# Second attention layer: own rows loaded in slot order, their scores copied out by a scan, and the residual sum moved to GpSimd

**Trace summary.** One profiled execution on the slowest core, in us unless ns is written; L12 is line 12 of the kernel. 1 busy time (PEld: TensorE's weight loads), 2 busy tenths in 40 slices (PEclk: granted clock), 3 DMA queues, 4 the chain that ended last, 5 costly groups with the idle time before them and its releaser, 6 DMA issues. The chain is left out here.

```text
span 6255.8 us, 85634 instructions
## 1 busy us (share of the span) xinstructions
PE 4133.4 (66%) x17854; PEld 2728.7 (44%) x17854; DVE 4512.4 (72%) x15647; ACT 2886.4 (46%) x7039; POOL 4319.2 (69%) x3928
## 2 busy tenths in 40 slices
PE   5569776435888866575322258788487777587876
PEld 3347454224666644364211135555254444243443
DVE  8868776875766767697433358888688888587776
ACT  1246365432333326465222258888444444344443
POOL 3767364665777767576888857666777777577775
PEclk8789997557999988798655579989755555688786
DMA  2543346985444438565666658888644444233332
GB/s 72 148 84 67 62 134 142 315 308 122 136 137 133 135 86 242 168 173 150 163 147 139 140 188 338 327 311 327 251 135 140 135 134 126 74 110 106 109 108 64
DMA packets 762286, 998.88 MB, mean 160 GB/s; under 512 B 353701, under 2 KB 561775, under 8 KB 749436
## 3 DMA queue, kind: packets, MB, share of 16 engines
q1 hardware_dynamic: 581916, 647.65, 32.6%
q0 software_dynamic: 180064, 348.06, 20.3%
HBM read 571.34 MB, written 480.27 MB: 168 GB/s over the span
## 5 line engine op out<-in xcount | busy, mean ns | idle before, releaser
L1601 PE MATMUL l_acc<-l_x,l_same 128*128 128x256 f32 x1200 | 411.2, 503 | 583.3 <-DMA l_x<-h_rows,l_at 487.0
L1601 PEld LDWEIGHTS l_acc<-l_x,l_same 128*128 128x128 f32 x1200 | 290.5, 254 | 679.5 <-issue 266.3
L1526 POOL DMA_INDIRECT l_x<-h_rows,l_at x400 | 443.5, 1109 | 131.6 <-issue 118.3
L760 PE MATMUL so_rank<-so_hot,ltri 128*128 128x256 bf16 x800 | 269.2, 336 | 336.7 <-DVE so_hot L658 331.1
L2015 PE MATMUL n_prod<-wg,n_xT 128*128 128x264 f32 x1568 | 489.1, 438 | 0.0
L1912 POOL TENSOR_SCALAR n_h<-n_rec 128x1024 f32<-128x1024 f32 x98 | 271.2, 2768 | 269.9 <-ACT n_rec L1954 269.8
L1536 POOL DMA_INDIRECT a_rows<-l_h,l_at_last x200 | 321.5, 1608 | 60.9 <-issue 59.7
L1689 DVE SCALAR_TENSOR_TENSOR l_square<-l_total 128x256 f32<-128x256 f32 x600 | 219.6, 421 | 191.4 <-ACT l_total L1647 191.4
L1647 ACT ACTIVATE l_total<-l_acc 128x1024 f32<-128x1024 f32 x150 | 153.1, 1021 | 437.9 <-PE l_acc L1601 437.2
L788 POOL DMA_INDIRECT s_sorted<-so_rows,so_at x200 | 204.6, 1023 | 192.3 <-DVE so_at L719 130.8
L2015 PEld LDWEIGHTS n_prod<-wg,n_xT 128*128 128x128 f32 x1568 | 284.4, 202 | 84.2 <-issue 8.5
(11 more groups left out here) (449 smaller groups left out, 14374.4 us busy)
## 6 DMA issues: line engine op xcount, KB each, us to landing
x_rows<-n_rec SPq DMA_DIRECT2D x98, 1056.0 KB
h_rows<-l_h SPq DMA_DIRECT2D x100, 512.0 KB
l_old<-h_rows SPq DMA_DIRECT2D x100, 512.0 KB
n_x<-x_in SPq DMA_DIRECT2D x98, 512.0 KB, 5.4
a_rows<-n_y SPq DMA_DIRECT2D x98, 512.0 KB, 5.1
n_x<-a_rows SPq DMA_DIRECT2D x98, 512.0 KB
x_rows<-n_x SPq DMA_DIRECT2D x98, 512.0 KB
out<-n_y SPq DMA_DIRECT2D x98, 512.0 KB
```

The lines of the kernel that those rows point to most:

```text
L760: pe.matmul(out, c.ltri[:, :], sh.hot2[:, t.slot(2) * K4 + k, :], start=True, stop=False)
L1526: pool.indirect_dma_start(x[:, u, k, :], None, table[:, :], bass.IndirectOffsetOnAxis(ap=at[:, u, k:k + 1], axis=0), bounds_check=rows - 1 ...
L1601: last = pe.matmul(acc[:, t.slot(accs), k, :], same[:, t.slot(4), k, :], x[:, t.slot(4), k, :], start=True, stop=True)
```

**Starting point.**

| what | before |
|---|---|
| median of the timed runs | 6241.22 us |
| GpSimd busy over the span | 4319.2 us (69%) |
| VectorE busy over the span | 4512.4 us (72%) |
| TensorE busy over the span | 4133.4 us (66%) |
| first indirect transfer of the second attention layer issued at | 5397.16 us, 13.32 us after the last scatter of the layer before it |
| last four spaced scatters start at | 6168.57, 6183.57, 6198.60, 6212.51 us |
| a scan of 8x512 / the 8x512 product with 0.2 on VectorE, in the second layer | 1.27 us / 0.68 us |

**Computes.**

```python
def _L3_gnn_ref(x, W_u, b_u, W_v, src, dst):       # 8 heads
    s_u = x @ W_u.T + b_u
    s_v = x @ W_v.T
    e = s_u[src] + s_v[dst]
    e = jnp.where(e >= 0, e, 0.2 * e)
    m = jax.ops.segment_max(e, dst, num_segments=n_nodes)
    e_exp = jnp.exp(e - m[dst])
    denom = jax.ops.segment_sum(e_exp, dst, num_segments=n_nodes)
    probs = e_exp / denom[dst]
    xh = x.reshape(n_nodes, head_dim, num_heads)
    msg = xh[src] * probs[:, None, :]
    out = jax.ops.segment_sum(msg, dst, num_segments=n_nodes)
    return out.reshape(n_nodes, dim)
...
x = _layernorm(x + _L2_gnn_ref(x, edge_index, L2_gnn_W, L2_gnn_att_src, L2_gnn_att_dst, L2_gnn_bias), axis=-1)
x = _layernorm(x + _L3_gnn_ref(x, L3_gnn_W_u, L3_gnn_b_u, L3_gnn_W_v, src, dst), axis=-1)
```

**Change tried.** In the first attention layer every finished group is also written, in slot order, to a new array `own_dram` by one plain transfer of 512 KB from SyncE's queue; ahead of that the reciprocal root of the row's variance is multiplied with a mask, so that rows of slots that aren't the last of their segment become zero. In the second layer one plain transfer loads these rows in place of 4 gathers. The own scores are then right in last slots alone, so ScalarE copies them out apart from the source scores, and a VectorE scan, run backwards over `joins` (1 where the next slot has the same node), copies them to the rest of each segment; the score of a segment that crosses a group's end comes from a prologue, which gathers the 50 rows concerned and makes their scores. GpSimd makes the residual sum between the gathers and the scatters, and the pipeline is one step deeper (scatter lags 11 in place of 9). The index phases, two of them, make `joins` and `is_last`.

```diff
+            dve.tensor_copy(joins[0:half, :, :], nextT[0:half, :, :]).then_inc(joined, 1)
+            dve.wait_ge(joined, 1)
...
+                dve.tensor_scalar(side["is_last"][:, h * half:(h + 1) * half], turn2[:, h, 0:half], FAR, None, ALU.is_lt)
...
@@ attention_two
+            def store_own(t):
+                sp.wait_ge(s("y_done"), t.g + 1)
+                sp.dma_start(edge_rows(c.own_dram, t.g), y[:, t.slot(4), :, :]).then_inc(kept[t.slot(4)], 16)
+            weave(sp, [stage(0, load), stage(10, store_own)])
+            for v in range(4):
+                sp.wait_ge(kept[v], len(range(v, GROUPS, 4)) * 16)
...
+                    dve.wait_ge(kept[v], t.turn(4) * 16)
...
+                chained("only_last", dve.tensor_tensor(rs[:, u, :], rs[:, u, :], side["is_last"][:, bass.ds(t.g * K4, K4)], ALU.mult), t.g)
...
@@ attention_three
-        xs, xd = sb("xs", [P, 8, K4, D]), sb("xd", [P, 8, K4, D])
-        at, at_last = sb("at", [P, 4, 2, K4], I32), sb("at_last", [P, 4, K4], I32)
-        keys, cuts = sb("keys", [P, 2, ROWS]), sb("cuts", [H, 2, ROWS + 1])
+        xs, xd = sb("xs", [P, 4, K4, D]), sb("xd", [P, 8, K4, D])
+        at, at_last = sb("at", [P, 4, K4], I32), sb("at_last", [P, 4, K4], I32)
+        keys, cuts, joins = sb("keys", [P, 2, ROWS]), sb("cuts", [H, 2, ROWS + 1]), sb("joins", [H, 2, ROWS])
+        end_key, end_at, end_row = sb("end_key", [GROUPS, 2]), sb("end_at", [GROUPS, 1], I32), sb("end_row", [GROUPS, D])
+        end_T, end_score, own_score = sb("end_T", [P, 2, GROUPS]), sb("end_score", [H, GROUPS]), sb("own_score", [H, ROWS])
+        own_raw = sb("own_raw", [H, 2, ROWS])
...
-                u, v = t.slot(4), t.slot(8)
+                u = t.slot(4)
                 pool.wait_ge(s("at"), t.g + 1)
-                if not t.early(8):
-                    pool.wait_ge(s("msg"), t.g - 7)
+                if not t.early(4):
+                    pool.wait_ge(s("msg"), t.g - 3)
                     pool.sem_inc(s("issuing"), 1)
-                    pool.wait_ge(s("summed"), t.g - 7)
+                    pool.wait_ge(s("xT0"), t.g - 3)
                 pool.sem_inc(s("issuing"), 1)
-                for to, kind, got in ((xs[:, v], OTHER, got_s[v]), (xd[:, v], OWN, got_d[v])):
-                    for k in range(K4):
-                        pool.indirect_dma_start(to[:, k, :], None, c.x3_dram[:, :],
-                                                bass.IndirectOffsetOnAxis(ap=at[:, u, kind, k:k + 1], axis=0)).then_inc(got, 16)
+                for k in range(K4):
+                    pool.indirect_dma_start(xs[:, u, k, :], None, c.x3_dram[:, :],
+                                            bass.IndirectOffsetOnAxis(ap=at[:, u, k:k + 1], axis=0)).then_inc(got_s[u], 16)
 
             def scatter(t):
-                v = t.slot(4)
+                v = t.slot(8)
                 pool.wait_ge(s("at_last"), t.g + 1)
                 pool.wait_ge(s("y_done"), t.g + 1)
                 pool.sem_inc(s("issuing"), 1)
                 for k in range(K4):
-                    pool.indirect_dma_start(c.out[:, :], bass.IndirectOffsetOnAxis(ap=at_last[:, v, k:k + 1], axis=0),
+                    pool.indirect_dma_start(c.out[:, :], bass.IndirectOffsetOnAxis(ap=at_last[:, t.slot(4), k:k + 1], axis=0),
                                             y[:, v, k, :], None, bounds_check=N - 1, oob_is_err=False).then_inc(sent[v], 16)
-            weave(pool, [stage(0, gather), stage(9, scatter)])
-            for v in range(4):
-                pool.wait_ge(sent[v], len(range(v, GROUPS, 4)) * 16 * K4)
+            def add_own(t):
+                v = t.slot(8)
+                pool.wait_ge(got_d[v], (t.turn(8) + 1) * 16)
+                pool.sem_inc(s("adding"), 1)
+                pool.wait_ge(s("total_used"), t.g + 1)
+                pool.sem_inc(s("adding"), 1)
+                pool.tensor_tensor(y[:, v, :, :], y[:, v, :, :], xd[:, v, :, :], ALU.add).then_inc(s("summed"), 1)
+
+            pool.wait_ge(s("end_at"), 1)
+            pool.indirect_dma_start(end_row[:, :], None, c.x3_dram[:, :], bass.IndirectOffsetOnAxis(ap=end_at[:, 0:1], axis=0))\
+                .then_inc(s("end_row"), 16)
+            weave(pool, [stage(0, gather), stage(7, add_own), stage(11, scatter)])
+            for v in range(8):
+                pool.wait_ge(sent[v], len(range(v, GROUPS, 8)) * 16 * K4)
...
+            def load_own(t):
+                if not t.early(8):
+                    sp.wait_ge(s("summed"), t.g - 7)
+                sp.dma_start(xd[:, t.slot(8), :, :], edge_rows(c.own_dram, t.g)).then_inc(got_d[t.slot(8)], 16)
+            sp.dma_start(end_key[:, :], side["keys"][1:EP + 1].rearrange("(g r) -> g r", r=ROWS)[:, ROWS - 2:ROWS]).then_inc(s("end_key"), 16)
+            weave(sp, [stage(0, load_own), stage(0, load)])
...
-                for i, (n, f) in enumerate((n, f) for n in range(2) for f in range(2)):
-                    last = pe.matmul(ps_score[0:H, :], c.wuv[:, f, n * H:(n + 1) * H], xT[:, n, f, :], start=(i == 0), stop=(i == 3))
+                for f in range(2):
+                    for n in range(2):
+                        last = pe.matmul(ps_score[32 * n:32 * n + H, :], c.wuv[:, f, n * H:(n + 1) * H], xT[:, n, f, :],
+                                         start=(f == 0), stop=(f == 1))
                 last.then_inc(s("scores"), 1)
+
+            pe.wait_ge(s("end_row"), 16)
+            for f in range(2):
+                last = pe.transpose(ps_back[:, f * GROUPS:(f + 1) * GROUPS], end_row[:, f * P:(f + 1) * P], c.ident[0:GROUPS, 0:GROUPS])
+            last.then_inc(s("end_turned"), 1)
+            pe.wait_ge(s("end_T"), 1)
+            for f in range(2):
+                last = pe.matmul(ps_back[0:H, 256:256 + GROUPS], c.wuv[:, f, H:2 * H], end_T[:, f, :], start=(f == 0), stop=(f == 1))
+            last.then_inc(s("end_scored"), 1)
+            pe.wait_ge(s("end_score"), 1)
...
+                act.activation(own_raw[0:H, u, :], ps_score[32:32 + H, :], ACT.Copy).then_inc(s("own_raw"), 1)
+                act.activation(e[0:H, u, :], ps_score[0:H, :], ACT.Identity, bias=c.bu_col[0:H, :]).then_inc(s("e_raw"), 1)
+
+            def ends():
+                act.wait_ge(s("end_turned"), 1)
+                act.activation(end_T[:, :, :], ps_back[:, 0:2 * GROUPS].rearrange("p (f g) -> p f g", f=2), ACT.Copy).then_inc(s("end_T"), 1)
+                act.wait_ge(s("end_scored"), 1)
+                act.activation(end_score[:, :], ps_back[0:H, 256:256 + GROUPS], ACT.Copy).then_inc(s("end_score"), 1)
...
+            ends()
             weave(act, [stage(0, places), stage(3, raw), stage(6, totals, 0), stage(2, copy, 0), stage(6, totals, 1), stage(2, copy, 1),
-                        stage(6, totals, 2), stage(4, weights), stage(6, totals, 3), stage(8, scale), stage(9, apply),
-                        stage(8, places_last)])
+                        stage(6, totals, 2), stage(4, weights), stage(6, totals, 3), stage(9, scale), stage(10, apply),
+                        stage(9, places_last)])
...
+            def own_scores(t):
+
+                u = t.slot(2)
+                dve.wait_ge(keyed[u], 48 * (t.turn(2) + 1))
+                dve.wait_ge(s("own_raw"), t.g + 1)
+                dve.wait_ge(s("e_raw"), t.g + 1)
+                dve.sem_inc(s("held"), 1)
+                chained("own_score", dve.tensor_tensor_scan(own_score[0:H, :][:, ::-1], joins[0:H, u, :][:, ::-1],
+                                                            own_raw[0:H, u, :][:, ::-1], end_score[0:H, bass.ds(t.g, 1)],
+                                                            ALU.mult, ALU.add), t.g)
+                chained("e_sum", dve.tensor_tensor(e[0:H, u, :], e[0:H, u, :], own_score[0:H, :], ALU.add), t.g)
+
             def maxima(t):
                 u = t.slot(2)
-                dve.wait_ge(s("e_raw"), t.g + 1)
-                dve.wait_ge(keyed[u], 32 * (t.turn(2) + 1))
+                own_scores(t)
...
             def divide(t):
-                u = t.slot(2)
+                u, v = t.slot(2), t.slot(8)
                 dve.wait_ge(s("total"), (t.g + 1) * K4)
-                if not t.early(2):
-                    dve.wait_ge(s("summed"), t.g - 1)
+                if not t.early(8):
+                    dve.wait_ge(sent[v], t.turn(8) * 16 * K4)
+                if not t.early(1):
+                    dve.wait_ge(s("total_used"), t.g)
+                dve.sem_inc(s("held"), 1)
                 chained("den", dve.reciprocal(den[:, :, :], total[:, u, :, D:W]), t.g)
-                dve.tensor_tensor(split(r[:, u, :, :]), split(total[:, u, :, 0:D]), spread(den[:, :, :]), ALU.mult).then_inc(s("total_used"), 1)
+                dve.tensor_tensor(split(y[:, v, :, :]), split(total[:, u, :, 0:D]), spread(den[:, :, :]), ALU.mult).then_inc(s("total_used"), 1)
 
             def finish(t):
-                v = t.slot(4)
-                if not t.early(4):
-                    dve.wait_ge(sent[v], t.turn(4) * 16 * K4)
```

(75 more changed lines are left out.)

**Outcome.** Change in run time: +0.83%.

The changed kernel took 6293.58 us (median of 4 runs, 6274.34 to 6313.84), against 6241.9 us of the kernel before beside it: a ratio of 1.0083, 95% interval 1.005 to 1.0115. It is slower by 0.5 to 1.2%. The profiled execution took 6274.34 us, with a span of 6272.5 us; it was the quickest of the four, while the profiled execution of the kernel before took 6257.55 us, 16 us over its median. So the two traces lie only 16.7 us apart, the medians 51.7 us.

What follows compares the result with a forecast made beforehand. GpSimd was taken to bound both attention layers. A second-layer gain of 62 us less 35 us given back left 27 us, so 6214 us, 8 times in 10 between 6172 and 6258 us; slower had 0.19.

Steps and rivals of the forecast that it cites:

- GpSimd bounds the layer, and four transfers less relieve it: Second attention layer: GpSimd is always occupied, period 16.1 us; 4 issues less leave 11.0 us before the sum.
- GpSimd's sum costs it 2.8 to 4.5 us: Second layer: the residual sum adds 2.8 to 4.5 us to GpSimd's 11.0, giving 13.8 to 15.5 us a period.
- VectorE needs 13.9 us, so both stand close together at 14.8 us: Second layer: VectorE loses the sum (1.26 us), gains scan (1.3) and addition (0.7); period 14.8 us, 62 us gained over 48 groups.
- TensorE was taken to be aside: Second layer: the period was estimated from GpSimd and VectorE alone; the forecast gives TensorE no term and no size.
- Costs given back: prologue 9, drain 8, index phases 3, the store 15 us: Prologue's serial chain, two more draining steps, index phases, and the first layer's store slowing issues 0.3 us a group: 35 us.
- The way to the other side: Store costs the first layer 50 us, GpSimd's sum takes 4.5 us, second layer gains only 30 us: about 6281 us.

Runs made afterwards that it cites:

- the run beside it: The changed kernel run again with no edit: 6302.07 us, a ratio of 1.0089 to the kernel before (6243.86 us).

**Why the prediction was wrong.**

The forecast was 6214 us, a gain; the kernel took 6293.58 us beside 6241.9. The period of the second attention layer (the time from one group of 512 edges to the next) was to fall from 16.1 to 14.8 us; it rose from 16.27 to 17.55 us.

**The main cause of the slowdown** is the residual sum on GpSimd. While that 128x1024 sum of two inputs runs, 2.37 us, an instruction of VectorE that reads two tiles doesn't get through: a 32x8 product that takes 0.16 us takes 2.77 us and ends with the sum. The stall falls on VectorE's part of a loop across engines. In this loop TensorE waits for the carry, VectorE's product that takes the running sum over to the next group; TensorE then sums, transposes and turns the weights back, and VectorE makes messages of them and, after its other work, the next carry. With the sum put back on VectorE, where it takes 1.23 us, the layer took 883.5 us in place of 932.6 and the period 16.62 us in place of 17.67. That is 49.1 of the 74.0 us that the layer had lost in the run beside it; by the kernel's time it is 23.6 of 58.2, in part because an earlier layer with the same code took 16 us more in that run (last section). With an idle sum on GpSimd beside that, which nobody waits for, the period was 18.25 us and the kernel 52.6 us slower. The Trainium skill, SBUF — State Buffer, section "SBUF: two separate sides", says that a GpSimd instruction and a VectorE instruction with two SBUF inputs take the shared port pair as an exclusive lock, whichever starts first having it for its whole instruction while the other is blocked. The trace agrees for the two-input sum: in 33 of the 50 periods the held instruction ends 0.02 to 0.05 us after it.

**Why no gain was left to pay for it.** Even without the sum on GpSimd the change gained nothing: the kernel was 35 us slower than before (6278.49 against 6243.86), although GpSimd then had 250 us of idle time ahead of its gathers in a stretch of 600. Its layer took 883.5 us against 858.6. VectorE's half of the loop, from the messages to the next carry, was as before (8.94 against 8.95 us) but for a wait at every eighth carry, at the turn of the unrolled loop, which grew from 0.5 us to 4.0 to 5.7 us: 0.4 us a period. What ends that wait the profile doesn't show, and no run tested it. The other half was as long as before too, 7.24 against 7.28 us, for other reasons. Before, VectorE had 4.1 us of work in it and waited for TensorE, which waited for source rows from the saturated GpSimd (40.4 us in 600). Now the rows are there, but VectorE has 6.1 us of work in it, 2.0 of them for the own scores, and TensorE, which had idled about 3 us or more for the carry, works at the low level of its clock in two periods of three and takes 6.6 to 8.4 us.

Step by step:

- *GpSimd bounds the layer, and four transfers less relieve it.* The relief came: GpSimd's busy time fell from 154.90 to 127.96 us in 200. That nothing else stood close was wrong: the loop through VectorE and TensorE needs 16.62 us when the sum is on VectorE, with GpSimd well off it, and GpSimd had needed 16.27.
- *GpSimd's sum costs it 2.8 to 4.5 us.* It took 2.37 us, less than the low end. The Trainium skill, GPSIMD Engine Reference, section 3.1, has 4497 ns for a sum of 2048 float32 elements, an estimate of 2.25 us for 1024; the trace agrees roughly. The price that mattered was VectorE's, which the forecast allowed for only inside this range and in the worst case, as a longer time of GpSimd's.
- *VectorE needs 13.9 us, so both stand close together at 14.8 us.* This is the step that failed. The work itself was summed rightly: by the traces VectorE's is 13.8 us (8.94 - 1.23 + 6.13). The step put at nothing what GpSimd's sum costs VectorE, and took the larger of two totals for the period, as if VectorE waited for nobody. In the changed kernel the stall adds 2.7 us (VectorE's half is 10.45 us where 8.94 - 1.23 = 7.71 are work), the wait for TensorE 0.8 us (the other half is 6.95 us where 6.13 are work), and the waits at every eighth carry 0.15 us beyond the stall: 13.84 + 2.74 + 0.82 + 0.15 = 17.55 us. That totals don't set the period was tested: with the scan and addition of own scores left out, 2.0 us of VectorE, it fell only from 17.55 or 17.67 to 17.38 us, as that work stands beside TensorE's.
- *TensorE was taken to be aside.* The half of the loop that it shares took 6.80 to 7.32 us on average in every kernel. In the changed one TensorE idled up to 7.7 us at a time for the carry, its granted clock fell from 0.83 to 0.74, and its eight transposes in this half took 1.97 us in most periods, where they took 1.10 at the high level.
- *Costs given back: prologue 9, drain 8, index phases 3, the store 15 us.* Prologue 8.3 and 8.8 us in two executions; from the first scatter behind the last gather to the end of the span 109.7 us against 102.3, so 7.4; from the last transfer of the sort to the message layer's first gather 56.5 us against 56.0, so 0.5. The store cost nothing that shows: the first attention layer took 890.0 and 894.0 us against 896.9, although the transfer engines' share rose by 0.1.
- *The way to the other side* gave 6281 us, which is near the result by luck: it had 50 us lost in the first attention layer, which did not happen, and a second layer that still gained 30 us; it lost 70.

**What to carry to other kernels.**

When an engine is saturated and is to be relieved, find the loop across the other engines first and measure its length: if it is as long as the saturated engine's period, nothing is won. Ask of each added instruction in which half of the loop it stands; 2.0 us beside another engine's work cost 0.2 to 0.3 us here. Don't price an elementwise instruction on GpSimd by its own time and GpSimd's idle time alone: for one with two inputs, add its whole time to VectorE (2.7 us here for 2.37), unless VectorE waits then anyway or works on one-input instructions. Where TensorE waits in such a loop, read its durations behind the wait: here they were those of half the clock.

**What was unexpected in the hardware.**

- The two-input sum on GpSimd held VectorE's two-input instructions alone. Row statistics, which read one tile, took their usual 0.38 us for four beside it, and the next two-input instruction then took 1.36 us in place of 0.13 and ended with the sum. In four of the 50 periods a two-input instruction of VectorE begun 0.3 to 0.8 us before the sum ended inside it at its usual time; the sum then took 2.6 us in place of 2.35.
- A one-input instruction of 128x1024 on GpSimd took longer than a two-input one (2.79 against 2.37 us, and 1.90 us with both inputs the same tile), but held VectorE for only about 1.1 of its 2.79 us; VectorE's two-input instructions then ran at their usual 0.42 us beside it. The lock for the whole instruction, as the Trainium skill has it (SBUF — State Buffer, section "SBUF: two separate sides"), is not what this run shows.
- TensorE's clock changed within a period. In the 20 of 33 periods of the changed kernel in which it had idled 3.1 to 7.7 us for the carry, it then ran at a granted clock of one half (eight transposes in 1.97 us); after 0.5 to 1.1 us of idle time it ran at full clock in ten of eleven (1.10 us).
- At every eighth carry, the turn of the unrolled loop, VectorE waited 0.5 us before, 4.4 to 5.1 us in two executions of the changed kernel, 4.0 to 5.7 us with the sum on VectorE, and 2.5 to 3.4 us with an idle instruction on GpSimd or without the own scores. Why is open.
- The message layer, whose code is the same in all kernels, took 863 us (to the next phase's first gather) before and 856 and 855 us in the two kernels without a tensor instruction on GpSimd in the last layer, but 823, 841, 833, 836 and 837 us in the five with one. Why is open. It hides a part of the loss: by the layer alone the changed kernel lost 70 and 74 us, by its total time 52 and 58.
